# Causal mask of the global attention: select on the exponentials by GpSimd in place of mask matmuls on the scores

**Profiler page.** One profiled execution on the slowest core, in us unless ns is written; L12 is line 12 of the kernel. 1 busy time (PEld: TensorE's weight loads), 2 busy tenths in 40 slices (PEclk: granted clock), 3 DMA queues, 4 the chain that ended last, 5 costly groups with the idle time before them and its releaser, 6 DMA issues.

```text
span 2321.4 us, 91758 instructions
## 1 busy us (share of the span) xinstructions
PE 2180.2 (94%) x39684; PEld 1681.4 (72%) x39684; DVE 1928.7 (83%) x2638; ACT 1704.0 (73%) x3504; POOL 1247.7 (54%) x685
## 2 busy tenths in 40 slices
PE   4789999998599999999999999999999999999996
PEld 2233333332389888888888888888888888888885
DVE  7687877775588888888888888888888888888887
ACT  3445667667278788788887887887887887887885
POOL 4601001000467667667676666776676776676771
PEclk8899999999699999999999999999999999999998
DMA  5401203001011112111121112111121111211111
GB/s 133 58 2 17 28 2 43 2 2 47 10 35 35 30 44 68 33 35 35 48 62 35 31 34 62 51 35 33 32 62 51 34 33 33 70 43 32 33 34 31
DMA packets 69736, 89.23 MB, mean 38 GB/s; under 512 B 23638, under 2 KB 38484, under 8 KB 69316
## 3 DMA queue, kind: packets, MB, share of 16 engines
q1 hardware_dynamic: 63191, 73.42, 12.2%
q0 software_dynamic: 6064, 9.92, 3.3%
q10 hardware_dynamic: 79, 0.02, 0.0%
HBM read 28.56 MB, written 4.39 MB: 14 GB/s over the span
## 4 chain that ended last, share of the span: by engine, by line
PE 45%; DVE 39%; issue 11%; ACT 2%; POOL 1%; DMA 1%; DVEq 0%; ACTq 0%; POOLq 0%; SPq 0%
PE bank L1127 7%; PE bank L1110 7%; PE bank L1134 5%; PE bank L1017 5%; PE bank L977 5%; PE bank L999 4%; DVE arena L1532 4%; DVE arena L1462 4%; DVE arena L1501 4%; DVE arena L1469 4%; DVE arena L1551 3%; DVE arena L1482 3%; PE bank L1090 3%; DVE arena L1522 3%; DVE arena L1348 3%
## 5 line engine op out<-in xcount | busy, mean ns | idle before, releaser
L721 POOL TENSOR_TENSOR arena<-arena 128x1024 f32<-128x1024 f32 x192 | 537.9, 2801 | 170.4 <-ACT arena L833 170.4
L789 ACT ACTIVATE arena<-bank 128x512 f32<-128x512 f32 (+3 forms) x640 | 317.7, 550 | 200.0 <-PE bank L999 121.4
L1110 PE MATMUL bank<-ident,arena 128*128 128x128 f32 x3072 | 427.4, 278 | 22.2 <-DVE arena L1482 8.4
L858 ACT ACTIVATE arena<-bank 128x512 f32<-128x512 f32 x768 | 415.0, 601 | 7.2 <-PE bank L1110 5.8
L1348 DVE TENSOR_REDUCE arena<-bank 128x1 f32<-128x1024 f32 (+7 forms) x384 | 335.6, 908 | 91.8 <-PE bank L980 53.6
L1110 PEld LDWEIGHTS bank<-ident,arena 128*128 128x128 f32 x3072 | 338.3, 141 | 74.3 <-DVE arena L1501 29.7
L833 ACT ACTIVATE arena<-bank 128x1024 f32<-128x1024 f32 x192 | 195.5, 1018 | 258.7 <-PE bank L1090 257.7
L1090 PE MATMUL bank<-wqk,arena 128*128 128x256 f32 (+1 forms) x1776 | 377.6, 358 | 3.4 <-DVE arena L1440 2.1
L742 POOL TENSOR_TENSOR arena<-arena 128x1024 f32<-128x1024 f32 x96 | 182.7, 1903 | 350.1 <-ACT arena L833 350.1
L1469 DVE TENSOR_REDUCE arena<-arena 128x16 f32<-128x1024 f32 x192 | 233.3, 1215 | 158.0 <-POOL arena L727 156.8
L1090 PEld LDWEIGHTS bank<-wqk,arena 128*128 128x128 f32 x1776 | 301.0, 191 | 42.8 <-DVE arena L1440 2.4
(11 more groups left out here) (164 smaller groups left out, 3702.3 us busy)
## 6 DMA issues: line engine op xcount, KB each, us to landing
arena<-arena SPq DMA_DIRECT2D x768, 64.0 KB, 2.0
arena<-qk_parts POOLq DMA_DIRECT2D x54, 128.0 KB, 9.2
wqk<-in_L_ffn_Wqkv SPq DMA_DIRECT2D x12, 512.0 KB, 4.6
qk_parts<-arena SPq DMA_DIRECT2D x24, 128.0 KB, 2.7
wv<-in_L_ffn_Wqkv SPq DMA_DIRECT2D x6, 512.0 KB, 4.2
wo<-in_L_ffn_Wo SPq DMA_DIRECT2D x6, 512.0 KB, 4.0
w<-in_L_ffn_W SPq DMA_DIRECT2D x6, 341.0 KB, 3.5
w<-in_L_ffn_W SPq DMA_DIRECT2D x6, 128.0 KB
```

Source lines behind the costliest of these rows:

```text
L721: gp.tensor_tensor(rots[:, s], raw_qk[:, s], tab(l, t, s, 1).to_broadcast([P, H, DH]), ALU.mult).then_inc(done, 1)
L789: act.activation(ring[:, u % 8, lo:QC], bank[:, 4 + u % 3, lo:QC], ACT.Exp, scale=SCALE1).then_inc(exp_done, 1)
L858: act.activation(dst, bank[:, src + b, :].rearrange("p (k t) -> p k t", k=4), ACT.Copy).then_inc(done, 1)
L1110: last = pe.transpose(bank[:, out + b, P * (i % 4):P * (i % 4) + P], src[:, i].rearrange("p h d -> p (h d)"), ident[:, :])
```

**Timings so far.**

| what | value |
|---|---|
| median of 3 runs | 2326.79 us |
| the profiled execution's own time | 2323.24 us |
| its span in the trace | 2321.4 us |
| TensorE busy, whole span | 2180.2 us (94%) |
| VectorE / ScalarE / GpSimd busy, whole span | 1928.7 / 1704.0 / 1247.7 us |
| 290 to 420 us, inside the global attention: TensorE busy | 124.71 of 130 us |
| same stretch: VectorE / ScalarE / GpSimd busy | 102.15 / 85.57 / 10.17 us |

**Computes.**

```python
def _L0_attn_ref(x, Wq, bq, Wk, bk, Wv, bv, Wo, bo):      # B=1, t=2048, C=128, H=16, hd=8
    q, k = split_heads(x @ Wq + bq), split_heads(x @ Wk + bk)
    v = split_heads(x @ Wv + bv)
    att = jnp.einsum('bhqd,bhkd->bhqk', q, k) * scale
    mask = jnp.tril(jnp.ones((t, t), dtype=bool))[None, None]
    att = jnp.where(mask, att, jnp.float32(-jnp.inf))
    att = jax.nn.softmax(att, axis=-1)
    y = jnp.einsum('bhqk,bhkd->bhqd', att, v)
    ...
# then: x + layernorm(attention(layernorm(x))), and six layers of local attention
# (window 32, rotary tables) and feed-forward, with the same outer form
```

**Patch.** The second matmul on a diagonal block (identity times the constant `trik`) is gone. After the four exponentials of a diagonal step GpSimd zeroes the part above the diagonal in all four heads with one `affine_select` of 4 x 128 elements a partition, and the values of that step wait for it. For the first chunk of queries (qc = 0), scores, exponentials and values now begin at the tile's own query, as they already did for the other chunks. The 24 products of `table` move from ahead of the second group's stack to behind the selects of the second and third group. The stacks of the third and fourth group are loaded from SyncE's queue instead of GpSimd's. `schedule()` is not touched.

```diff
         def first_query(qc, kt):
-            return P * max(0, kt - QC // P * qc) if qc else 0
+            return P * max(0, kt - QC // P * qc)
+        def diagonal(k, qc, kt):
+            return (k * NQC + qc) * (QC // P) + kt - QC // P * qc + 1
...
@block.sync
             for k, what, *i in order:
                 if what == "turn" and (k, i[0]) != (0, 0):
                     maxima(sp, k, k % 2, i[0])
+                if what == "pv" and i[0] == NS - 1 and k + 2 < NHG:
+                    sp.wait_ge(pv_done, NS * (k + 1))
+                    stack(sp, k + 2, k % 2, (0, 1), 0, T, stack_more)
+                    clear_maxima(sp, k % 2, stack_more)
...
@block.gpsimd
-            for ph in range(PHASES):
-                for s in range(2):
-                    for cs, o, i, m in ((0, 0, 0, DH), (1, 0, half, half), (1, half, 0, half)):
-                        gp.tensor_tensor(table[...], qks[...], rot[...], ALU.mult).then_inc(table_ready, 1)
-            gp.wait_ge(table_ready, 6 * PHASES)
-            ones_row(gp, 1, ones_in)
-            for g in range(1, NHG):
-                if g == 1:
-                    gp.wait_ge(max_in, 32)
-                if g >= 2:
-                    gp.wait_ge(pv_done, NS * (g - 1))
-                stack(gp, g, g % 2, (0, 1), 0, T, stack_in)
-                clear_maxima(gp, g % 2, stack_in)
+            zero = gp.to_reg(0.0)
+            for k in range(NHG):
+                for s, (qc, kt) in enumerate(steps):
+                    if kt >= QC // P * qc:
+                        lo = first_query(qc, kt)
+                        u = HG * (s % 2)
+                        gp.wait_ge(exp_done, HG * NS * k + HG * (s + 1))
+                        gp.affine_select(out=ring[:, u:u + HG, lo:lo + P], in_=ring[:, u:u + HG, lo:lo + P],
+                                         pattern=[[0, HG], [1, P]], compare_op=ALU.is_ge, fill=zero, base=0,
+                                         channel_multiplier=-1).then_inc(masked, 1)
+                        if k and 0 <= diagonal(k - 1, qc, kt) - 1 < 6 * PHASES:
+                            table_part(diagonal(k - 1, qc, kt) - 1)
+                    if k == 0 and s == QC // P - 1:
+                        ones_row(gp, 1, ones_in)
+                        gp.wait_ge(max_in, 32)
+                        stack(gp, 1, 1, (0, 1), 0, T, stack_in)
+                        clear_maxima(gp, 1, stack_in)
...
@block.tensor
             def scores(k, slot, s, h):
-                r = kt - QC // P * qc
-                last = mm(bank[:, b, lo:QC], kst[...], qst[...], start=True, stop=True)
-                if r >= 0:
-                    hi = P * (r + 1)
-                    last = mm(bank[:, b, lo:hi], identb[:, :], trik[:, QC - hi + lo:QC], start=False, stop=True,
-                              skip_group_check=True)
-                last.then_inc(score_ready, 1)
+                mm(bank[:, b, lo:QC], kst[...], qst[...], start=True, stop=True).then_inc(score_ready, 1)
             def values(k, s):
-                pe.wait_ge(exp_done, HG * NS * k + HG * (s + 1))
+                if kt >= QC // P * qc:
+                    pe.wait_ge(masked, diagonal(k, qc, kt))
+                else:
+                    pe.wait_ge(exp_done, HG * NS * k + HG * (s + 1))
```

More of the change, by code:

```diff
@@ L96, in constants @@
     tri_q = np.where(r[None, :] > r[:, None], NEG, 0)
-    tri_k = np.zeros((P, QC))
-    tri_k[:, :QC - P] = NEG
-    tri_k[:, QC - P:] = np.where(r[:, None] > r[None, :], NEG, 0)
     f = lambda x: np.ascontiguousarray(x, dtype=np.float32)
@@ L104, in constants @@
         "c_rot": f(rot), "c_back": f(back), "c_centre": f(centre), "c_pattern": b(pattern),
-        "c_select": b(select), "c_tri_q": b(tri_q), "c_tri_k": b(tri_k),
+        "c_select": b(select), "c_tri_q": b(tri_q),
         "c_ident": f(np.eye(P)), "c_mean": f(np.full((P, P), 1.0 / C)),
@@ L283, in build @@
         mpart = part(3, P, dt=BF16)[0:HG * 4]
-        trik = part(QC, dt=BF16)
         triq = part(P, dt=BF16)
@@ L296, in build @@
         y1T = arena[:, 10752:11776].rearrange("p (c n) -> p c n", c=2)
+        used[0] += QC // 2
         stage_1 = used[0]
@@ L384, in build @@
         parts_ready = sem("parts_ready")
+        masked = sem("masked")
+        stack_more = sem("stack_more")
         first_keys = [sem(f"first_keys_{c}") for c in range(len(CHUNKS))]
@@ L462, in build @@
         z_ready = sem("z_ready")
-        NCONST = 12
+        NCONST = 11
         NSTACK = 19
@@ L670, in _ @@
                            (pattern[:, :, :], "pattern"), (select[:, :, :], "select"),
-                           (trik, "tri_k"), (triq, "tri_q")):
+                           (triq, "tri_q")):
                 gp.dma_start(dst, a[f"c_{n}"]).then_inc(const_in, 16)
@@ L694, in _ @@
             half = DH // 2
-            for ph in range(PHASES):
-                for s in range(2):
-                    for cs, o, i, m in ((0, 0, 0, DH), (1, 0, half, half), (1, half, 0, half)):
-                        gp.tensor_tensor(table[:, ph, :, s, cs, i:i + m], qks[:, s, :, i:i + m],
-                                         rot[:, ph, 2 * s + cs:2 * s + cs + 1, o:o + m].to_broadcast([P, L, m]),
-                                         ALU.mult).then_inc(table_ready, 1)
-            gp.wait_ge(table_ready, 6 * PHASES)
@@ L702, in _, with table_part @@
-            ones_row(gp, 1, ones_in)
-            for g in range(1, NHG):
-                if g == 1:
-                    gp.wait_ge(max_in, 32)
-                if g >= 2:
-                    gp.wait_ge(pv_done, NS * (g - 1))
-                stack(gp, g, g % 2, (0, 1), 0, T, stack_in)
-                clear_maxima(gp, g % 2, stack_in)
+            def table_part(j):
+                ph, s = j // 6, j // 3 % 2
+                cs, o, i, m = ((0, 0, 0, DH), (1, 0, half, half), (1, half, 0, half))[j % 3]
+                gp.tensor_tensor(table[:, ph, :, s, cs, i:i + m], qks[:, s, :, i:i + m],
+                                 rot[:, ph, 2 * s + cs:2 * s + cs + 1, o:o + m].to_broadcast([P, L, m]),
+                                 ALU.mult).then_inc(table_ready, 1)
@@ L962, in scores_for_max @@
                         pe.wait_ge(ones_in, 16)
-                    if g:
-                        pe.wait_ge(stack_in, 16 * NSTACK * g)
+                    if g == 1:
+                        pe.wait_ge(stack_in, 16 * NSTACK)
+                    elif g:
+                        pe.wait_ge(stack_more, 16 * NSTACK * (g - 1))
                 if g == 0 and (h, t % 4, c) == (0, 0, 0):
@@ L997, in scores @@
                 pe.wait_ge(exp_done, HG * NS * k + (u - 2 if u >= 3 else 0))
-                r = kt - QC // P * qc
-                last = mm(bank[:, b, lo:QC], kst[:, bass.ds(slot, 1), h, P * kt:P * kt + P],
-                          qst[:, bass.ds(slot, 1), h, QC * qc + lo:QC * qc + QC], start=True, stop=True)
-                if r >= 0:
-                    hi = P * (r + 1)
-                    last = mm(bank[:, b, lo:hi], identb[:, :], trik[:, QC - hi + lo:QC], start=False, stop=True,
-                              skip_group_check=True)
-                last.then_inc(score_ready, 1)
+                mm(bank[:, b, lo:QC], kst[:, bass.ds(slot, 1), h, P * kt:P * kt + P],
+                   qst[:, bass.ds(slot, 1), h, QC * qc + lo:QC * qc + QC], start=True, stop=True).then_inc(score_ready, 1)
             def values(k, s):
```

**After the run.** New time over old: 1.0063, so slower.

| | us | against the kernel before |
|---|---|---|
| before, 4 runs | 2324.42 | |
| after, 4 runs | 2339.65 (2336.73 to 2344.09) | 1.0063, 95% interval 1.0047 to 1.0078: 14.6 us slower |

The forecast was 2318 us, within 2294 to 2350, and faster as the likeliest outcome. The kernel became slower. (The 14.6 us are the ratio less one, times 2325 us; the medians differ by 15.2 us.)

What follows compares the result with a forecast made beforehand. The prediction took TensorE to bound the stage, busy 124.71 of 130 us between 290 and 420 us. With 29 us saved and 20 us lost, about 9 us gained, it forecast 2318 us, range 2294 to 2350 us.

Steps and rivals of the forecast that it cites:

- the shorter exponentials, the table and the stack loads are off the path: Claim that shorter exponentials, the moved `table` products and the moved stack loads do not affect TensorE's time; no size given.
- Saving: Work leaving TensorE: mask matmuls, first-chunk scores and values; together about 29 us saved.
- 11 and 8 us for masks: Mask matmuls on TensorE: 208 of 128 columns save 11 us, 48 wider ones in the first chunk about 8 us.
- 5 for scores: First chunk's rows begin at their own query, saving six blocks a head, 16 times over: 5 us.
- 5 for values: First chunk's values shrink from 1.05 us a step towards 0.43 us: 5 us saved.
- Selects: 64 value steps wait for a GpSimd select, 67 us in all, 30% of it exposed: 20 us lost.
- the second hand-over: Extra hand-over for each select before the values, put at 0.15 us beside 0.9 us for the select.
- The slack before the values: Diagonal steps: 1.4 us of slack at 290 us hides the select; two thirds of value steps wait 0.4 us for exponentials.
- The other side as predicted: TensorE's order suits values directly after exponentials; 70% of 67 us shows, 47 lost against 29, 2345 us; slower 0.32.

**Why the prediction was wrong.**

**The cause of the outcome.** The change made the kernel 14.6 us slower, because two costs outweighed one gain. The gain: without mask matmuls and with shorter first rows, with no selects in their place and the stack loads (18 loads of 128 KB that fill the query and key operands of a group) on GpSimd's queue, the kernel was 17.9 us faster than before. The first cost is the move of the third and fourth group's stack loads from GpSimd's queue to SyncE's, ahead of the row maxima that TensorE waits for: put into the kernel before by itself, it cost 10.9 us; taken back in the kernel after, by issuing the stacks from GpSimd (about 10 us later than in the kernel before), it gave 11.8 us. The second cost is the selects: leaving them out of the kernel after gave 14.1 us, and putting them in with the stacks on GpSimd's queue cost 20.7 us. Neither cost alone makes the outcome: with the stacks back on GpSimd's queue the kernel was 2.8 us slower than before, and with the selects left out instead 0.5 us. The parts do not simply add: without selects the move cost 18.4 us, with them 11.8. Each of these differences is good to 4 or 5 us.

**The step that failed: "the shorter exponentials, the table and the stack loads are off the path".** It put the stack loads at nothing and gave no row for it. They share SyncE's queue with the row maxima (12 KB for each chunk, written out and read back into the query operand), which TensorE does wait for. The write of the maxima was issued 7.5 us after the last of 18 loads (228.31 to 235.78 us), and landed after 25.9 us in place of 10.7; TensorE, which takes its work in fixed order, stood still for 7.0 us in the second group, and its granted clock, 1.00 in the 7 us before the stop, was 0.67 in the 7 us after it. Swapping the order on the same queue (maxima first, then the stacks) brought the write down to 1.4 us and gave back the 12 us. The diff showed this: the `stack` call stands in SyncE's loop between two calls of `maxima`.

Two things can make the 25.9 us, and the runs do not part them: the write stands behind the loads in one queue, and from that queue the loads take 30 to 36 us in place of 20. In the kernel before, too, the write was issued behind the loads, though in another queue, and landed only as their traffic ended, after 10.7 and 13.2 us; TensorE came later than that and did not wait. The Trainium skill, "DMA: Bandwidth & Descriptors", section "Queues, rings and completion order", states that SyncE owns one row of DMA rings, that each DMA engine consumes a ring in order, and that it takes turns between rows. The order within a ring agrees with the trace: behind the loads in the same queue the write landed when they were through. Taking turns agrees with the 4.2 us of a write issued 0.7 us after the first of GpSimd's loads; it does not account for the 10.7 and 13.2 us of the kernel before, and there the measurement decides.

**Saving: predicted 29 us, measured 17.9 us.** The sum added the issue time of the matmuls that go: 11 and 8 us for masks, 5 for scores, 5 for values. (Unrounded its terms make about 27 us.) With the first rows shortened alone the kernel was 12.1 us faster, where these terms give about 16. What was left then were 256 mask matmuls of 128 columns, 13 us by their spacing of 0.05 us; leaving them out came with the other 5.8 us. Every term was counted at what it takes of TensorE's issue, as if TensorE were full. TensorE is 96% busy in the modelled sense between 290 and 420 us, but its weight loads wait for ScalarE and VectorE, and the three largest of these waits grew by 9 us (185.8 to 194.8) when the work went. The reading is that busy time was taken as a limit where part of it was latency. No run shows how the 11 us that did not come divide between this, the later stacks and the size of the terms.

The two missed terms make the miss of some 24 us, from 9 us faster to 14.6 us slower: 11.8 us of the stacks and 11 us of the saving. With either of them as predicted, the kernel would have stayed within some 3 us of the kernel before by the sum.

**Selects: predicted 20 us, measured 20.7 us with the stacks on GpSimd's queue and 14.1 us with them on SyncE's.** The total agrees in part by luck. One select took 0.64 us, not 0.9. The 0.15 us for the second hand-over stood on no row; it was 0.04 us, as the timeline of the kernel after shows:

```profile
381.80 0.64 POOL L718 TENSOR_SCALAR_AFFINE_SELECT arena<-arena 128x512 f32<-128x512 f32 x1 [16.85 <-ACT arena L807]
...
382.48 1.05 PE L1034 MATMUL bank<-arena 128*9 128x512 f32 x8 [0.80 <-POOL arena L718]
```

The select ends at 382.44 and the values start at 382.48. So 64 selects make about 64 x 0.68 = 44 us, not 67, and a third to a half of it showed, where 30% was expected. The slack before the values was also read in part from the wrong row: the 106 waits of 0.4 us for the last exponential are waits of weight loads, and the value matmuls of the kernel before waited for it only four times between 110 and 640 us:

```profile
PE bank L1017 <- ACT arena L789: 1.9, 4, 1.0
```

After the change they waited 27 times for a select, 16.1 us in all. The exchange itself was poor: the 256 narrow mask matmuls were worth 5.8 us, and the 64 selects that replaced them cost 14 to 21 us, because a select stands between the exponential and the values, and in 27 of some 60 steps it was not hidden.

**The other side as predicted.** It was to come from 70% of the selects' time showing, 47 of 67 us, and 2345 us. That was not the way. The measured 2339.65 us lies near it by luck: it came from a term that was not in the sum and from a saving that was too large in it.

**What to carry to other kernels.**

When a transfer moves to another queue, ask what is issued behind it there, and not only who waits for it: a small transfer on the critical path belongs ahead of bulk loads. A queue of its own did not spare it the wait here (10.7 and 13.2 us); it only came in time. Work that leaves a busy engine is worth its spacing only where nothing else ends the wait; here some 60% of the counted time came out. A step put between producer and consumer (exponential, select, values) costs its own latency wherever the order leaves no slack, even on an idle engine; and a change of several parts is best timed in its parts, since here one line brought 12.1 us and the others took away more.

**What the runs showed of the hardware.**

- The stack loads kept the DMA engines busy to 0.5 in the mean from SyncE's queue (66 GB/s between 225 and 235 us) and to 1.0 from GpSimd's (121 GB/s). The Trainium skill, "DMA: Bandwidth & Descriptors", section "Why a DMA increments its semaphore by 16 and not by 1", states that a DMA is spread over the largest number of engines up to 16 that divides the slowest dimension of both sides, some direct copies of GpSimd's queue excepted. Those of the stack loads are 8 long, and the share of one half on SyncE's queue agrees. The 1.0 on GpSimd's queue does not follow from the rule and would be such an exception.
- A write of 12 KB took 1.4 us with no loads under way, 4.2 us when issued 0.7 us after the first of GpSimd's loads, 10.7 and 13.2 us behind all or nearly all of them, and 23.1 and 25.9 us behind 18 loads of 128 KB of its own queue.
- `affine_select` of 512 f32 elements a partition took 0.64 us on GpSimd (1.25 ns an element), less than the multiply of 384 elements (1.00 us).
- After 7 us without matmuls TensorE's granted clock was 0.67 in the next 7 us; a score matmul of 512 columns took 0.61 us there in place of 0.39.
